# A graph layer whose row gathers are shared between GpSimd and SyncE

**Trace summary.** How to read it: one execution, slowest core, us unless ns; L and a number is a source line. 1 busy time by engine, 2 the same in 40 slices (tenths; PEclk the granted TensorE clock), 3 DMA queues, 4 the chain that set the end, 5 groups by cost and what they waited for, 6 DMA issues and landing times.

```text
span 2081.6 us, 32559 instructions
## 1 busy us (share of the span) xinstructions
PE 1582.6 (76%) x7556; PEld 885.2 (43%) x7556; DVE 1263.8 (61%) x6935; ACT 764.6 (37%) x1453; POOL 1502.1 (72%) x1594
## 2 busy tenths in 40 slices
PE   3678887777777777777787777777777777877788
PEld 2344444444444444344444444443444434434445
DVE  6677765666666555565556556565565555556555
ACT  5535443444443333333333333333333333333333
POOL 7567777777777777777777777777777777777712
PEclk9789989989989988988889889888888898888889
DMA  9322222222222222222222222222222222222101
GB/s 220 91 55 58 57 56 52 51 51 52 56 52 51 51 52 51 53 56 51 52 52 56 52 51 51 52 56 51 52 51 56 52 51 52 52 51 57 43 17 47
DMA packets 168271, 118.15 MB, mean 57 GB/s; under 512 B 30481, under 2 KB 141450, under 8 KB 168234
## 3 DMA queue, kind: packets, MB, share of 16 engines
q0 software_dynamic: 50048, 51.30, 12.5%
q1 hardware_dynamic: 118042, 65.85, 11.2%
q10 hardware_dynamic: 144, 0.63, 0.1%
HBM read 107.84 MB, written 6.40 MB: 55 GB/s over the span
## 4 chain that ended last, share of the span: by engine, by line
POOL 64%; issue 21%; PE 9%; DVE 2%; ACT 2%; DMA 1%; DVEq 0%; POOLq 0%; ACTq 0%
POOL hrow L400 64%; ACT hn L461 1%; PE l L916 1%; PE l L914 1%; PE agg L924 1%; PE l L1022 1%; DVE onehot L722 1%; PE l L936 1%; PE l L1029 1%; PE l L1034 1%; PE l L896 1%; PE ta L1045 1%; DVE hrow L728 1%; PE tb L1045 0%; ACT h L497 0%
## 5 line engine op out<-in xcount | busy, mean ns | idle before, releaser
L400 POOL DMA_INDIRECT hrow<-h_tab,src_tab x1500 | 1419.6, 946 | 463.8 <-issue 455.5
L722 DVE TENSOR_SCALAR onehot<-iota,dst_tab,rstd 128x64 f32<-128x64 f32 x1564 | 381.0, 336 | 0.0
L904 PE MATMUL ta<-ident,hrow 128*128 128x128 f32 x782 | 160.4, 340 | 270.7 <-DMA hrow<-h_tab,src_tab 255.7
L896 PE MATMUL l<-h,w 128*128 128x512 f32 x392 | 221.1, 646 | 151.6 <-ACT h L497 150.1
L480 ACT ACTIVATE h<-l,w 128x512 f32<-128x512 f32 x196 | 134.5, 686 | 475.7 <-PE l L916 475.7
L914 PE MATMUL l<-xT,w 128*128 128x512 f32 x392 | 285.5, 822 | 0.0
L904 PEld LDWEIGHTS ta<-ident,hrow 128*128 128x128 f32 x782 | 104.4, 167 | 424.5 <-DMA hrow<-h_tab,src_tab 394.7
L916 PE MATMUL l<-xT,w 128*128 128x512 f32 x392 | 250.8, 728 | 2.8 <-ACT xT L475 2.8
L676 DVE BATCH_NORM_STATS2 bn<-t2a 128x6 f32<-128x64 f32 x784 | 112.6, 217 | 216.0 <-PE t2a L910 216.0
L676 DVE BATCH_NORM_STATS2 bn<-t2b 128x6 f32<-128x64 f32 x780 | 112.1, 217 | 194.6 <-PE t2b L910 194.0
L924 PE MATMUL agg<-onehot,cen 128*64 128x64 f32 x3128 | 225.3, 226 | 3.6 <-DVE onehot L722 3.6
(11 more groups left out here) (155 smaller groups left out, 1601.7 us busy)
## 6 DMA issues: line engine op xcount, KB each, us to landing
arow<-in_edge_attr_dram SPq DMA_DIRECT2D x195, 256.0 KB
hrow<-h_tab,src_tab POOLq DMA_INDIRECT x1500
node_in<-zeros SPq DMA_DIRECT2D x1, 3328.0 KB, 23.7
xn<-in_x_dram SPq DMA_DIRECT2D x3, 1024.0 KB, 8.8
h_tab<-hn SPq DMA_DIRECT2D x3, 1024.0 KB
out_dram<-res SPq DMA_DIRECT2D x12, 256.0 KB, 2.1
nat<-in_src_dram SPq DMA_DIRECT2D x1, 768.0 KB
nat<-in_dst_dram SPq DMA_DIRECT2D x1, 768.0 KB
```

The source lines that it names most:

```text
L400: pool.indirect_dma_start(out=hrow[0:n, g % SLOTS, j, :], out_offset=None, in_=table, in_offset=bass.IndirectOffsetOnAxis(ap=indices(j)[0: ...
L722: last = nc.vector.tensor_scalar(onehot[:, j, q, :], iota[:, :], dst_tab[:, bass.ds(i * CPG - CPG + q // 2, 1), q % 2:q % 2 + 1], rstd[:, ...
L896: pe.matmul(ps_l2[:, 0:m], wl2[:, :], h1[:, 0:m], start=True, stop=True).then_inc(s_l2, 1)
L904: last = pe.transpose(ps_ta[:, c * P:(c + 1) * P], hrow[:, s, 2 * c:2 * c + 2, :].rearrange("p t d -> p (t d)"), ident[:, :])
```

**Timings so far.**

| | before |
|---|---|
| median of 3 (lowest, highest) | 2084.75 us (2084.07, 2086.32) |
| profiled execution: its time, its span | 2083.39 us, 2081.6 us |
| PE busy | 1582.6 us (76%) |
| DVE busy | 1263.8 us (61%) |
| ACT busy | 764.6 us (37%) |
| POOL busy | 1502.1 us (72%) |
| gathers from `h_tab` (L400, 1,500 of them) | 1419.6 us busy, 946 ns each, 455.5 us of issue ahead of them |
| chain that ended last | POOL 64%, issue 21%, PE 9% |

**Computes.**

```python
h = relu(layernorm(x))                              # [12500, 64]
msg = mlp1(concat([h[src], edge_attr], 1))          # [200000, 64]; three layers, layer norm, a last layer
agg = segment_sum(msg, dst, 12500)                  # [12500, 64]
out = x + h + mlp2(concat([h, agg, u[batch]], 1))   # batch is all zeros
```

**Modification.** The nodes are normalized ahead of the first group, 5/8 of each piece by ScalarE and 3/8 by VectorE, and the table's four stores come before the zero fill of `node_in` and most attribute loads. The raw groups are 5 in place of 8, the slots 8 in place of 4. Nodes go into `node_in` along with groups 4 to 29, a block of 512 with each, in place of half a block. From group 40, one tile in every eighth group, 18 in all, is not gathered by GpSimd: SyncE reads its 128 indices into registers, 16 with each of eight groups, and issues one DMA of one row (256 bytes) for each, into one of two buffers `own`. The indices of the 18 tiles are first copied to one row of `hn`, when the nodes have been used. The middle loops run over 16 groups in place of 4, nine times.

```diff
-    SLOTS = 4
+    SLOTS = 8
...
-    RAWS = 8
-    I0 = RAWS + 1
-    I1 = I0 + PARTS
+    RAWS = 5
+    I0 = 4
+    I1 = I0 + NBE + 5
+    LOOP = 2 * SLOTS
+    LOOPS = (GROUPS - 3 - I1) // LOOP
+    TURNS = 2 * LOOPS
+    I2 = I1 + LOOPS * LOOP
+    OWN = I1 + 5
+    EACH = P // SLOTS
...
+    HANDED = {}
+    for m in range(TURNS):
+        HANDED[OWN + m * SLOTS] = (TILES - 1,)
+    def taken(g):
+        if g < GROUPS - 1:
+            return [(j, P) for j in range(TILES) if j not in HANDED.get(g, ())]
+        return [(j, TAILROWS[j // 2]) for j in range(2 * TAILC)]
...
+        def source_row(r):
+            return hn[r:r + 1, :, :].rearrange("o a d -> o (a d)")[:, 0:TURNS * P].bitcast(i32).rearrange("o (m p) -> o m p", p=P)
+        own_src = source_row(32)
+        own = sb("own", [P, 2, 2, H])
...
+        def tile_sources(g, t):
+            e0 = g * GROUP + (CPG - 1) * CHUNK
+            return src[e0:e0 + TURNS * SLOTS * GROUP].rearrange("(o m e) -> o m e", o=1, e=SLOTS * GROUP)[:, :, t:CHUNK:2]
...
@@ SyncE, after load_nat(0, src), load_x(0), load_x(1)
-            first_attr(0)
-            load_nat(1, dst, s_natd)
             load_x(2)
             sp.wait_ge(s_zero, 2)
             sp.dma_start(xn[0:LASTP, (NBLK - 1) * HALF:NBLK * HALF, :].rearrange("p t d -> p (t d)"),
                          node_tail(x)).then_inc(s_x[-1], 16)
+            load_nat(1, dst, s_natd)
+            first_attr(0)
+            first_attr(1)
+            store_h(0)
+            store_h(1)
...
-            first_attr(1)
+            store_h(2)
+            store_h(3)
...
+            sp.wait_ge(s_xs, 2 * NBE)
+            sp.wait_ge(s_hTc, NBE)
+            with nc.allow_non_contiguous_dma("every other value"):
+                sp.dma_start(own_src, tile_sources(OWN, 1)).then_inc(s_ownix, 16)
+            sp.wait_ge(s_ownix, 16)
+            own_regs = [sp.alloc_register(f"own_row{c}") for c in range(EACH)]
+            with sp.Fori(0, LOOPS) as n:
+                for k in range(2):
+                    first = OWN + k * SLOTS
+                    for q in range(SLOTS):
+                        load_attr(n * LOOP + (first - 7 + q), (first - 7 + q) % 2)
+                        if q == 0:
+                            sp.wait_ge(s_tra, n * LOOP + (first - LOOP + 1))
+                        sp.reg_load(own_regs, own_src[0:1, bass.ds(n * 2 + k, 1), q * EACH:(q + 1) * EACH])
+                        own_rows = [sp.snap(r, min_val=0, max_val=N - 1) for r in own_regs]
+                        for e in range(EACH):
+                            p = q * EACH + e
+                            sp.dma_start(own[p:p + 1, k, 1, :], h_tab[bass.ds(own_rows[e], 1), :]).then_inc(s_own[k], 16)
+            for g in range(OWN - 7 + TURNS * SLOTS, GROUPS - 1):
+                load_attr(g, g % 2)
...
@@ GpSimd
+            def gather(g, table, indices):
+                for j, n in taken(g):
+                    beside_own = j == TILES - 2 and HANDED.get(g) == (TILES - 1,)
+                    to = own[0:n, (g - OWN) // SLOTS % 2, 0, :] if beside_own else hrow[0:n, g % SLOTS, j, :]
                     pool.indirect_dma_start(
-                        out=hrow[0:n, g % SLOTS, j, :], out_offset=None, in_=table,
+                        out=to, out_offset=None, in_=table,
...
@@ VectorE, node_piece
+                for t in range(tv, t1):
+                    last = nc.vector.tensor_scalar(hn[:, t, :], xn[:, t, :], tst[:, 1, t - t0:t - t0 + 1], trstd[:, t:t + 1],
+                                                   ALU.subtract, ALU.mult)
+                last.then_inc(s_hnv, 1)
...
@@ TensorE, edge_iter
+                    if owned is not None:
+                        m, count = owned
+                        pe.wait_ge(s_own[m], count)
+                        last = pe.transpose(ps_ta[:, (CPG - 1) * P:CPG * P],
+                                            own[:, m, :, :].rearrange("p t d -> p (t d)"), ident[:, :])
```

More of the change, by code:

```diff
@@ L55, in gnn_layer @@
     AGGW = NBE * NODES + WIN
-    NPT = HALF // 2
-    PARTS = 2 * NBE
-    RAWS = 8
-    I0 = RAWS + 1
-    I1 = I0 + PARTS
-    assert PARTS % SLOTS == 0 and (GROUPS - 3 - I1) % SLOTS == 0 and GROUPS - 3 > I1
+    RAWS = 5
[7 more added lines that the diff above has]
+    EACH = P // SLOTS
     PAD = -float(1 << 22)
@@ L79, in gnn_layer, with landed @@
     TAILROWS = [min(P, (E - FULL * GROUP - c * CHUNK) // 2) for c in range(TAILC)]
+    HANDED = {}
[5 more added lines that the diff above has]
+        return [(j, TAILROWS[j // 2]) for j in range(2 * TAILC)]
+    def landed(g):
+        return 16 * sum(len(taken(h)) for h in range(g % SLOTS, g + 1, SLOTS))
     h_tab = nc.dram_tensor("h_tab", [N, H], f32).ap()
@@ L94, in gnn_layer @@
         hn = sb("hn", [P, NBE * HALF, H])
-        hs = sb("hs", [P, 2, NPT, H])
+        assert TURNS * P <= NBE * HALF * H
+        def source_row(r):
+            return hn[r:r + 1, :, :].rearrange("o a d -> o (a d)")[:, 0:TURNS * P].bitcast(i32).rearrange("o (m p) -> o m p", p=P)
+        own_src = source_row(32)
         nat = sb("nat", [P, 2, CBLK, CHUNK], i32)
-        natf = sb("natf", [P, 2, CBLK, CHUNK])
+        natf = sb("natf", [P, CBLK, CHUNK])
         base_f = sb("base_f", [P, CBLK])
@@ L139, in gnn_layer @@
         bo_all = sb("bo_all", [P, H])
-        res = sb("res", [P, 2, 2 * HALF, H])
+        res = hn[:, 0:4 * HALF, :].rearrange("p (k t) d -> p k t d", k=2)
         slow_raw = sb("slow_raw", [SLOW, H])
@@ L168, in gnn_layer @@
         s_tstat = sem("s_tstat")
-        s_hn = sem("s_hn")
+        s_hn, s_hnv = sem("s_hn"), sem("s_hnv")
+        s_own, s_ownix = [sem("s_own0"), sem("s_own1")], sem("s_ownix")
         s_tabst = sem("s_tabst")
-        s_hs = sem("s_hs")
         s_var, s_root = sem("s_var"), sem("s_root")
@@ L225, in tiles @@
         def tiles(p):
-            return XPIECES[p][0] * HALF, XPIECES[p][1] * HALF
+            t0, t1 = XPIECES[p][0] * HALF, XPIECES[p][1] * HALF
+            return t0, t0 + (t1 - t0) * 5 // 8, t1
+        def tile_sources(g, t):
+            e0 = g * GROUP + (CPG - 1) * CHUNK
+            return src[e0:e0 + TURNS * SLOTS * GROUP].rearrange("(o m e) -> o m e", o=1, e=SLOTS * GROUP)[:, :, t:CHUNK:2]
         block = ctx.enter_context(nc.Block())
@@ L300, in store_h @@
                 sp.wait_ge(s_hn, p + 1)
+                sp.wait_ge(s_hnv, p + 1)
                 if p + 1 < len(XPIECES):
@@ L324, in _ @@
             sp.dma_start(node_in[0:H, NBE * NODES:AGGW], zeros[:, 0:WIN]).then_inc(s_zeroa, 16)
[L325 to L336, removed]
+            for g in range(2, 5):
+                load_attr(g, g % 2)
+            for g in range(5, 9):
+                load_attr(g, g % 2)
+            with sp.Fori(9, 33, 2) as g:
+                load_attr(g, 1)
+                load_attr(g + 1, 0)
+            sp.wait_ge(s_xs, 2 * NBE)
[17 more added lines that the diff above has]
+            for g in range(OWN - 7 + TURNS * SLOTS, GROUPS - 1):
+                load_attr(g, g % 2)
             g = GROUPS - 1
@@ L395, in _ @@
             pool.tensor_tensor(lnw[:, 2, :], lnw[:, 2, :], ident[0:H, 0:H], ALU.add).then_inc(s_const, 1)
-            def gather(g, table, rows_of, indices):
-                for j, n in enumerate(rows_of):
+            def gather(g, table, indices):
+                for j, n in taken(g):
+                    beside_own = j == TILES - 2 and HANDED.get(g) == (TILES - 1,)
+                    to = own[0:n, (g - OWN) // SLOTS % 2, 0, :] if beside_own else hrow[0:n, g % SLOTS, j, :]
                     pool.indirect_dma_start(
-                        out=hrow[0:n, g % SLOTS, j, :], out_offset=None, in_=table,
+                        out=to, out_offset=None, in_=table,
                         in_offset=bass.IndirectOffsetOnAxis(ap=indices(j)[0:n, :], axis=0)).then_inc(s_hg[g % SLOTS], 16)
             for g in range(GROUPS):
-                rows_of = [P] * TILES if g < GROUPS - 1 else [n for n in TAILROWS for t in range(2)]
                 if g < 2:
                     pool.wait_ge(s_ix[g], 16)
-                    gather(g, x, rows_of, lambda j: idx[:, g, j:j + 1])
+                    gather(g, x, lambda j: idx[:, g, j:j + 1])
                     continue
@@ L415, in _ @@
                     pool.wait_ge(s_tra, g - SLOTS + 1)
-                gather(g, x if g < RAWS else h_tab, rows_of, lambda j: src_tab[:, g * CPG + j // 2, j % 2:j % 2 + 1])
+                gather(g, x if g < RAWS else h_tab, lambda j: src_tab[:, g * CPG + j // 2, j % 2:j % 2 + 1])
             pool.wait_ge(s_flag, 1)
@@ L428, in _ @@
                         in_offset=bass.IndirectOffsetOnAxis(ap=slow_idx[:, 0:1], axis=0)).then_inc(s_fg, 16)
-            pool.wait_ge(s_xs, 2 * PARTS)
+            pool.wait_ge(s_xs, 2 * NBE)
             for q in range(PAIRS):
@@ L452, in node_root, with node_piece, edge_iter @@
             def node_root(p):
-                t0, t1 = tiles(p)
+                t0, _, t1 = tiles(p)
```

(139 more changed lines are left out.)

**After the run.** New time over old: 0.9847, so faster.

The changed kernel takes 2052.39 us (median of 4 runs, 2049.58 to 2054.09) against 2084.41 us before (2080.63 to 2086.32): a ratio of 0.9847, with a 95% interval of 0.9829 to 0.9865, or 32.0 us less. The profiled execution took 2049.58 us, with a span of 2047.6 us.

The account below looks back on a forecast made before the run. The prediction took GpSimd to bound the kernel where the change acts: 2084.75 - 22.5 (gathers taken off) - 17.4 (waits removed) + 5 (table stall) = 2050 us, with a range of 2036 to 2080 us.

Parts of the forecast that it names:

- The bound: GpSimd's gathers: one starts every 1.25 us, a group of eight costs 10.0 us; TensorE, busy 76%, follows.
- 18 x 1.25 = 22.5 us forecast: GpSimd's gathers: 18 of 1,564 taken off, once in every eight groups, saving 22.5 us, all on the path.
- The waits at the start: GpSimd's six early waits for TensorE's transposes: eight slots should remove their 17.4 us, one alone being 9.05 us.
- a stall for the table: GpSimd's sixth group: raw groups end near 55 us, last table store near 60 us; about 5 us come back.
- the end after the last gather stays: Stretch behind GpSimd's last gather: claimed to stay, with no term for it in the sum.
- the two halves that were forecast: SyncE's group: 16 x 0.25 = 4 us of row issues, as much again for registers and addresses; some 8 to 9 us.
- The way to the other side that was named: SyncE's rows at 0.65 us: group about 11 us, attributes late, 144 groups 1.15 us longer, about 2210 us; slower: 0.19.

**Why the prediction was right, and which terms made it so.**

**The bound.** It was said that GpSimd bounds the kernel, with a gather every 1.25 us and nothing to wait for after the start. The runs bear it out. With all of the change but SyncE's row copies the kernel took 2071.51 us, with them 2052.39 us: 18 gathers fewer on GpSimd brought 19.1 us by the medians, and 23.3 us by the end of the last gather in the profiled executions, against 18 x 1.25 = 22.5 us forecast. The medians' share is the smaller for two reasons that the runs show: with the copies the stretch behind the last gather is 1.8 us longer (106.8 us against 105.0 us), and the profiled execution with the copies, at 2049.58 us, was the fastest of its four.

**The waits at the start.** It was said that eight slots remove the 17.4 us in which GpSimd waited for TensorE to free a slot. They did: no such wait is in the profile after, and without SyncE's copies, too, the gathers ended 1980.24 - 1964.11 = 16.1 us earlier than before (13.9 us by the medians, 2071.51 us against 2085.39 us measured beside it). It is the slots that do it and not the early table alone: with the early table and four slots GpSimd waited 19.1 us and the kernel took 2088.39 us, no faster than before (ratio 1.0016, interval 1.0006 to 1.0025). Whether eight slots would do as much with the late table was not tried. The forecast of 17.4 us is 1.3 us above the 16.1 us, mostly because a gather that no longer waits for TensorE still has its 0.30 us of issue: without SyncE's copies 1,562 gathers have that, 476.0 us in all, against 1,557 and 474.4 us before. The early table is what the raw groups' number rests on: they are five in place of eight, and the sixth group needs the stored table at 57.8 us.

**The main cause**, then, is that GpSimd, which paces the kernel, ends its gathers 39.4 us earlier in the profiled execution (1940.82 us against 1980.24 us): 23.3 us because SyncE copies 18 of the 1,564 tiles, and 16.1 us because eight slots, with the early table, leave it nothing to wait for. The forecast for the two was 22.5 + 17.4 = 39.9 us.

**The two terms that were wrong, and cancelled.** It was said that about 5 us come back as a stall for the table, whose last store was put near 60 us, and that the end after the last gather stays. Neither held. The last store was issued at 52.59 us and the gather from the table followed the raw ones at the usual 0.30 us: no stall. But the stretch from the last gather to the end grew from 101.4 to 106.8 us, by 5.4 us. Split at the start of the last store to `out`, 3.4 us of it lie behind that store and 2.0 us ahead of it. The 3.4 us come with the eight slots: from the last store to the end are 7.8 us in all three kernels with eight and 4.4 us in both with four, and two of these kernels differ in the slots alone. There GpSimd's last instruction, a DRAIN, takes 8.90 us in place of 3.68 us. The 2.0 us come with the clock: TensorE worked the last full group in a stretch of 8 us at a mean granted clock of 0.65, part of it at 1.2 and not 2.4 GHz, where it had 1.00 before: two pairs of 512-column matmuls took 1.91 us in place of 1.02 us, 2 x 0.89 = 1.8 us in all. It had stood idle 2.79 us for its rows ahead of that group, against 1.01 us before; before, a stretch at the low level came one group earlier, after 2.83 us of idle time, where GpSimd was still gathering and it cost nothing. The runs do not tie this piece to the change: with all of it but SyncE's copies the last full group ran at 1.00, and with four slots besides it ran at 0.65 again. One execution of each kernel is compared here, so how often the low stretch falls there is not known. So 2050 us came near with some 5 of its 40 us put in the wrong place; that the two errors cancel, a stall that did not come and an end that grew, is luck.

**SyncE.** It was said that sixteen rows, one index load and one attribute load take SyncE 8 to 9 us, under a group's 9.85 us but not far under it. It is 8.85 to 9.2 us in the two groups shown, a little over that: 0.40 us for the attributes, 1.80 us until the first row, of which loading the 16 indices into registers is 1.14 us, and 0.40 to 0.42 us a row, of which the issue itself is 0.228 us. Of the two halves that were forecast, 4 us for sixteen issues and as much again for registers and addresses, the issues took 16 x 0.228 = 3.6 us and all the rest but the attributes 4.8 to 5.2 us. Its waits for TensorE in the 1,402 us of copying fell from 1301.2 us to 83.4 us, which is its whole reserve. The way to the other side that was named, a group of 11 us on SyncE and some 2210 us, is real: with six more copies a group took 11.1 us, TensorE waited 306.1 us for attributes in place of 21.2 us, GpSimd waited 139.4 us for TensorE in place of none, and the kernel took 2197.25 us in the one run that was made. The Trainium skill (GPSIMD Engine Reference, section "Key points") says of GpSimd: "Use for indirect/gather DMAs (only option)". For one instruction that follows a list of indices this case has nothing against it; but rows whose indices are read into registers were gathered by SyncE here, at 0.40 to 0.42 us for a row of 256 bytes, where GpSimd takes 1.25 us for 128 of them.

**What to carry to other kernels.**

When one engine paces a kernel at a fixed price for each instruction, an idle engine can take a share even at a far worse price (here 8 x 1.80 + 128 x 0.41 = 67 us of SyncE for a tile of 128 rows that costs GpSimd 1.25 us), as long as its period, with the work it already had, stays under that of the one that paces; measure that period, since 6 more row copies on 16 turned 32.0 us gained into 112 us lost. A ring that is filled by the pacing engine should be deep enough for the consumer's late start, and an early producer without the deeper ring only moves the wait. What is saved ahead of the last instruction of the pacing engine is not all kept: look at the stretch behind it as well.

**What was not expected.**

The close of the program cost 3.4 us more with eight slots. In the changed kernel, in the one without SyncE's rows and in the one with more rows GpSimd's closing DRAIN took 8.90 us and ended 0.2 us ahead of the end of the span; before, and in the kernel with four slots, it took 3.68 and 3.67 us. The lines with eight slots and no rows, and with four slots:

```profile
L98 POOLq DRAIN  x1: 8901/8901/8901, 2059.9 to 2059.9; - x1
```

```profile
L99 POOLq DRAIN  x1: 3674/3674/3674, 2082.2 to 2082.2; - x1
```

These two kernels differ in the slots alone, in the size of `hrow` and in the number of its semaphores, and both moved 128 packets on the instruction queue, so the amount of code that was loaded does not tell them apart. The list of waits names TensorE's sequencer here, which had finished long before: what a wait is put down to is worth comparing with the instructions that end near it. Why the DRAIN takes longer stays open. Also not expected was how little a row's own issue is of its price on SyncE: 0.228 us of some 0.41 us, with 0.029 us for the register move; rows that reused a register took 1.81 to 2.22 us for six, 0.30 to 0.37 us each.
